# Graph layer with residual norm: one gather fewer, filler matmuls on TensorE between the two stages, three products on GpSimd and another order at the end

**Profile.** One profiled execution on the slowest core, in us unless ns is written; L12 is line 12 of the kernel. 1 busy time (PEld: TensorE's weight loads), 2 busy tenths in 40 slices (PEclk: granted clock), 3 DMA queues, 4 the chain that ended last, 5 costly groups with the idle time before them and its releaser, 6 DMA issues.

```text
span 810.3 us, 13731 instructions
## 1 busy us (share of the span) xinstructions
PE 662.4 (82%) x3362; PEld 393.7 (49%) x3362; DVE 718.7 (89%) x1268; ACT 658.2 (81%) x1234; POOL 589.2 (73%) x602
## 2 busy tenths in 40 slices
PE   1277887787777878886777887699999999999995
PEld 1244554444544444454444444356555565655554
DVE  4789999999999989898989888478999999999987
ACT  0577987887978877787777773499999999999996
POOL 7777777777777777777777775777777777777720
PEclk9999999999999988899989888699999999999997
DMA  6454444544445444444444434534444454444421
GB/s 104 56 137 111 107 105 104 130 116 106 104 104 129 117 104 104 104 104 105 104 104 104 102 80 126 155 99 143 137 138 139 136 149 125 150 136 138 125 66 63
DMA packets 143134, 92.51 MB, mean 114 GB/s; under 512 B 69749, under 2 KB 121159, under 8 KB 143067
## 3 DMA queue, kind: packets, MB, share of 16 engines
q1 hardware_dynamic: 117910, 65.58, 28.1%
q0 software_dynamic: 18816, 25.73, 15.8%
q10 hardware_dynamic: 6378, 0.90, 0.8%
HBM read 53.35 MB, written 39.84 MB: 115 GB/s over the span
## 4 chain that ended last, share of the span: by engine, by line
POOL 45%; ACT 26%; issue 23%; PE 3%; DVE 2%; DMA 1%; ACTq 1%; POOLq 0%; SPq 0%; DVEq 0%
POOL rows_in L556 45%; ACT state L1206 6%; ACT state L1173 6%; ACT same_bc L1190 5%; ACT work L1184 3%; ACT state L1178 3%; ACT z_log L1196 2%; PE psum L1061 1%; PE psum L1052 1%; DMA rows_in<-in_x_dram,src_idx 0%; PE psum L1069 0%; ACT z_inv L1199 0%; DMA src_slot<-in_src_dram 0%; PE psum L974 0%; DVE z_var L902 0%
## 5 line engine op out<-in xcount | busy, mean ns | idle before, releaser
L556 POOL DMA_INDIRECT rows_in<-in_x_dram,src_idx x368 | 347.9, 946 | 112.2 <-issue 111.6
L573 POOL DMA_INDIRECT agg<-seg_rows,pair_row x196 | 213.7, 1090 | 65.1 <-issue 58.8
L1124 ACT ACTIVATE off_p<-node_ids,minus_p 128x128 bf16<-128x128 bf16 x392 | 119.2, 389 | 27.9 <-issue 27.9
L974 PE MATMUL psum<-state,ident 128*128 128x512 f32 x98 | 68.5, 786 | 60.2 <-DVE state L770 60.2
L1052 PE MATMUL psum<-w_t,same_bc 128*128 128x64 f32 x784 | 99.9, 281 | 0.0
L1052 PEld LDWEIGHTS psum<-w_t,same_bc 128*128 128x128 f32 x784 | 92.9, 194 | 11.3 <-issue 11.3
L1061 PE MATMUL psum<-state,mean_w 128*128 128x512 f32 x196 | 95.9, 611 | 1.9 <-ACT state L1173 1.9
L886 DVE SCALAR_TENSOR_TENSOR same_bc<-psum,b_c,state 128x1024 f32<-128x1024 f32 (+1 forms) x50 | 63.0, 1262 | 25.6 <-ACT state L1208 25.6
L1117 ACT ACTIVATE psum<-psum 128x512 f32<-128x512 f32 x49 | 28.5, 582 | 69.9 <-PE psum L978 69.6
L770 DVE TENSOR_TENSOR_SCAN state<-same_bc,state,psum 128x512 f32<-128x512 f32 x49 | 62.2, 1270 | 19.5 <-PE psum L1018 19.3
L815 DVE TENSOR_SCALAR hot_c<-col_ids,dst_c 128x196 bf16<-128x196 bf16 x392 | 76.2, 287 | 1.6 <-issue 1.4
(11 more groups left out here) (187 smaller groups left out, 1274.9 us busy)
## 6 DMA issues: line engine op xcount, KB each, us to landing
seg_rows<-row_out SPq DMA_DIRECT2D x98, 256.0 KB, 2.9
rows_in<-in_x_dram SPq DMA_DIRECT2D x48, 256.0 KB, 2.8
out_dram<-row_out SPq DMA_DIRECT2D x48, 256.0 KB, 2.4
rows_in<-in_edge_attr_dram SPq DMA_DIRECT2D x91, 128.0 KB, 2.5
rows_in<-in_x_dram,src_idx POOLq DMA_INDIRECT x368, 2.5
agg<-seg_rows,pair_row POOLq DMA_INDIRECT x196
rows_in<-in_edge_attr_dram ACTq DMA_DIRECT2D x6, 128.0 KB, 4.6
seg_rows<-in_x_dram SPq DMA_DIRECT2D x1, 512.5 KB
```

The costliest lines, as they stand in the source:

```text
L556: nc.gpsimd.indirect_dma_start(out=x_src[:, slot, k, half, :], out_offset=None, in_=x, in_offset=bass.IndirectOffsetOnAxis(ap=which, axis= ...
L573: nc.gpsimd.indirect_dma_start(out=agg[:, j % AHEAD, 2 * q:2 * q + 2, :].rearrange("p k c -> p (k c)"), out_offset=None, in_=seg_rows[:, : ...
L974: t.matmul(drop_ps[:, s.slot % 2, :], ident[:, :], state[:, 0, late(s.slot)], start=True, stop=False, skip_group_check=True)
L1124: ins = a.activation(off_p[:, 2 * k + half, :], node_ids[:, :], ACT.Abs, bias=minus_p[:, bass.ds(h.j * G + k, 1), half])
```

**Timings so far.**

| What | Before |
|---|---|
| time, median of 3 runs | 812.36 us (811.62 to 812.39) |
| the profiled execution's own time | 812.1 us |
| its span in the profile | 810.3 us |
| busy: VectorE, TensorE, ScalarE, GpSimd | 718.7, 662.4, 658.2, 589.2 us |
| granted TensorE clock, 20 to 400 us | 0.94 |
| granted TensorE clock, 500 to 520 us | 0.62 |
| granted TensorE clock, 600 to 700 us | 1.00 |
| granted TensorE clock, 800 us to the end | 0.50 |

**Task.**

```python
# 50000 nodes and 50000 edges of 64 numbers; dst is sorted
msg   = relu(x[src] + edge_attr) + 1e-7
m     = segment_max(msg, dst)
e     = exp(msg - m[dst])
alpha = e / segment_sum(e, dst)[dst]
out   = segment_sum(alpha * msg, dst) + x           # 50000 x 64
h     = relu(layer_norm(out @ W1.T + b1) * g1 + be1) # 50000 x 128
y     = x + (h @ W2.T + b2)                          # 50000 x 64
result = (y - mean(y)) / sqrt(var(y) + 1e-5)
```

**Patch.** Six things are altered. (1) A gather whose 128 edges all lie behind the end of the list is not issued: `halves_of` gives 1 only for the last 128 places of edge step 48, which is the last gather of all. (2) `keep_clock` puts four (or eight) 128x128 matmuls, whose results nobody reads, on TensorE at places around the end of the edges, the first two blocks of the nodes and the last block. (3) The last product of node blocks 45, 46 and 47 is made by GpSimd in place of VectorE. (4) In block 48 the turned sums are copied on ScalarE, and the first layer runs on TensorE, ahead of block 47's squares and means. (5) The first piece of block 48's second layer goes into the other PSUM bank (`ot_ps`), without waiting until block 47's bank was read. (6) The waits on the products are split between two semaphores.

```diff
+        def halves_of(j, k):
+            return 2 if HALF + j * GROUP + k * P < E else 1
...
-        def y_of(i):
-            return y_ps if i == 0 else ot_ps
+        def y_of(s, i):
+            return ot_ps if s.known and s.j == NB - 1 and i == 0 else y_ps
...
 @block.gpsimd
                 for k in range(G):
-                    for half in range(2):
+                    for half in range(halves_of(j, k)):
...
+            for j in range(NB - POOLED - 1, NB - 1):        # POOLED = 3
+                pool.wait_ge(out_stored[(j - 4) % R], 16 * ((j - 4) // R + 1))
+                pool.wait_ge(zinv_made, j + 1)
+                nc.gpsimd.tensor_tensor(res[:, j % 4], z[:, j % 4], z_inv[:, j % 2].rearrange(
+                    "p (k a) -> p k a", a=1).broadcast_to((P, K, C)), ALU.mult).then_inc(pool_normed, 1)
...
 @block.vector, nodes, step -4
                     for i, _h, k in pieces(s):
+                        if s.known and NB - POOLED - 1 <= s.j < NB - 1:
+                            continue
...
 @block.tensor
+            def keep_clock(bank, n):
+                for i in range(4 * n):
+                    t.matmul(bank[:, i % 4 * P:i % 4 * P + P], ident[:, :], center[:, :], start=True, stop=True)
...
 edges, ahead of the wait for maxed
+                if s and s.known and s.j == NI - 1:
+                    pe.wait_ge(weighed, NI - 1)
+                    keep_clock(msg_ps[:, NI % 2, :], 1)
+                if q and q.known and q.j == NI - 1:
+                    keep_clock(msg_ps[:, NI % 2, :], 1)
...
 edges, behind the transposes of hold
+                if q and q.known and q.j >= NI - 2:
+                    keep_clock(msg_ps[:, NI % 2, :], 1)
...
                     for k in range(G):
-                        pe.wait_ge(gathered[n.slot][k], 32 * n.turn + 32)
+                        pe.wait_ge(gathered[n.slot][k], 32 * n.turn + 16 * (halves_of(n.j, k) if n.known else 2))
...
             pe.wait_ge(m_dve, MERGED)
+            keep_clock(y_ps, 1)
...
+            def first_layer(s):
+                pe.wait_ge(o_copied, s.j + 1)
+                wait(pe, h_scaled, s.j - 1)
+                for half in range(2):
+                    ins = t.matmul(h_ps[:, s.slot % 2, half, :], ...)
+                ins.then_inc(h_made, 1)
+                if s.known and s.j < 2:
+                    keep_clock(y_ps, 1)
...
 nodes, second layer
-                    wait(pe, z_made, s.j)
+                    if s.known and s.j == NB - 1:
+                        pe.wait_ge(hlog_made, NB + 1)
+                        keep_clock(var_ps[:, 0, :], 2)
                     for i, _h, k in pieces(s):
+                        if not (s.known and s.j == NB - 1 and i == 0):
+                            wait(pe, z_made, s.j)
...
+                s = slot.step(0)
+                if s and s.known and s.j == NB - 1:
+                    first_layer(s)
                 s = slot.step(-1)          # means of the squares, as before
...
                 s = slot.step(0)
-                if s:
-                    (first layer, as in first_layer)
+                if s and not (s.known and s.j == NB - 1):
+                    first_layer(s)
...
 @block.scalar, nodes
+                s = slot.step(0)
+                if s and s.known and s.j == NB - 1:
+                    turned_copy(s)         # wait o_turned and h_made, copy ot_ps to o_t
                 s = slot.step(-1)          # squares, as before
...
                 s = slot.step(0)
-                if s:
-                    (copy, as in turned_copy)
+                if s and not (s.known and s.j == NB - 1):
+                    turned_copy(s)
```

More of the change, by code:

```diff
@@ L107, in gnn_resnorm @@
     AHEAD = 4
+    POOLED = 3
     MERGED = 12
@@ L322, in gnn_resnorm @@
         normed = sem("normed")
+        pool_normed = sem("pool_normed")
         out_stored = [sem(f"out_stored{i}") for i in range(R)]
@@ L495, in _, with result_of @@
             sp.sem_inc(rows_ready, 1)
+            def result_of(s):
+                if s.known and NB - POOLED - 1 <= s.j < NB - 1:
+                    sp.wait_ge(pool_normed, s.j + POOLED + 2 - NB)
+                elif s.known and s.j == NB - 1:
+                    sp.wait_ge(normed, NB - POOLED + 1)
+                else:
+                    wait(sp, normed, s.j + 1)
             def nodes(slot):
@@ L508, in nodes @@
                 if s:
-                    wait(sp, normed, s.j + (2 if s.known and s.j == NB - 1 else 1))
+                    result_of(s)
                     if s.known and s.j == NB - 1:
@@ L907, in nodes @@
                         dve.wait_ge(y_made, s.j + 1 + i)
-                        v.tensor_tensor(z[:, s.slot % 4, k], y_of(i)[:, 0:n * C].rearrange("p (k c) -> p k c", k=n),
+                        v.tensor_tensor(z[:, s.slot % 4, k], y_of(s, i)[:, 0:n * C].rearrange("p (k c) -> p k c", k=n),
                                         x_in[:, s.slot, k], ALU.add).then_inc(z_made, 1)
@@ L1031, in _ @@
             pe.wait_ge(weighed, NI)
+            def first_layer(s):
+                pe.wait_ge(o_copied, s.j + 1)
+                wait(pe, h_scaled, s.j - 1)
+                for half in range(2):
+                    ins = t.matmul(h_ps[:, s.slot % 2, half, :], w1_t[half * C:half * C + C, :],
+                                   o_t[half * C:half * C + C, s.slot % 2, :], start=True, stop=True)
+                ins.then_inc(h_made, 1)
+                if s.known and s.j < 2:
+                    keep_clock(y_ps, 1)
             def nodes(slot):
@@ L1043, in nodes @@
                 if s:
-                    wait(pe, z_made, s.j)
+                    if s.known and s.j == NB - 1:
+                        pe.wait_ge(hlog_made, NB + 1)
+                        keep_clock(var_ps[:, 0, :], 2)
                     for i, _h, k in pieces(s):
+                        if not (s.known and s.j == NB - 1 and i == 0):
+                            wait(pe, z_made, s.j)
                         ks = range(*k.indices(K))
                         n = len(ks)
-                        t.matmul(y_of(i)[:, 0:n * C], ones_b[:, :], b2_part[:, :].rearrange("p (a c) -> p a c", a=1).broadcast_to((3, n, C)),
+                        t.matmul(y_of(s, i)[:, 0:n * C], ones_b[:, :], b2_part[:, :].rearrange("p (a c) -> p a c", a=1).broadcast_to((3, n, C)),
                                  start=True, stop=False, skip_group_check=True)
@@ L1051, in nodes @@
                         for a, m in enumerate(ks):
-                            ins = t.matmul(y_of(i)[:, a * C:(a + 1) * C], h_n[:, s.slot % 2, m % 2, m // 2 * P:(m // 2 + 1) * P],
+                            ins = t.matmul(y_of(s, i)[:, a * C:(a + 1) * C], h_n[:, s.slot % 2, m % 2, m // 2 * P:(m // 2 + 1) * P],
                                            w2_t[:, :], start=False, stop=(a == n - 1), skip_group_check=True)
                         ins.then_inc(y_made, 1)
+                s = slot.step(0)
+                if s and s.known and s.j == NB - 1:
+                    first_layer(s)
                 s = slot.step(-1)
@@ L1165, in _, with turned_copy @@
             act.dma_start(seg_rows[MID_ROW:MID_ROW + 2, :], mid_rows[:, :]).then_inc(mid_stored, 16)
+            def turned_copy(s):
+                act.wait_ge(o_turned, s.j + 1)
+                wait(act, h_made, s.j - 1)
+                a.activation(o_t[:, s.slot % 2], ot_ps, ACT.Copy).then_inc(o_copied, 1)
             def nodes(slot):
+                s = slot.step(0)
+                if s and s.known and s.j == NB - 1:
+                    turned_copy(s)
                 s = slot.step(-1)
@@ L1174, in nodes @@
                 s = slot.step(0)
-                if s:
-                    act.wait_ge(o_turned, s.j + 1)
-                    wait(act, h_made, s.j - 1)
-                    a.activation(o_t[:, s.slot % 2], ot_ps, ACT.Copy).then_inc(o_copied, 1)
+                if s and not (s.known and s.j == NB - 1):
+                    turned_copy(s)
                 s = slot.step(-4)
@@ L1192, in nodes @@
                 if s:
-                    wait(act, normed, s.j - 1)
+                    if s.known and s.j - 2 >= NB - POOLED - 1:
+                        act.wait_ge(pool_normed, s.j - 2 + POOLED + 2 - NB)
+                    else:
+                        wait(act, normed, s.j - 1)
                     for i, _h, k in pieces(s):
```

**Estimate beforehand.** Bound by engines waiting in a chain between edges and nodes and at the last block; the full TensorE and ScalarE middle only shifts. 0.8 + 2.6 - 0.3 + 0.2 = 3.3 us gives about 809.0, stated 808.8; range 806.8 to 811.2 us.

**Outcome.** The kernel needs nearly the same time, 0.27% more.

The change made the kernel slower: 814.01 us (median of 9 runs, 813.24 to 815.36) against 812.31 us (9 runs), a ratio of 1.0027 with a 95% interval of 1.0018 to 1.0036. The profiled execution took 814.99 us with a span of 813.2 us; it lies on the long side of its nine, so its 2.9 us of span over the kernel before are more than the 1.7 us of the medians.

A forecast was written before the change was run, and what follows sets the result against it.

The forecast's parts named there:

- block 47's product: At the last blocks: of this product's 0.68 us, about 0.5 us lies on the chain and is gained.
- the case against: Clock stays low despite fillers, which delay real work at half speed; GpSimd's products slow VectorE: 814.2 us; slower given 0.04.
- block 48's first layer: At the end: about 1.1 us, now ahead of block 47's means; full ScalarE passes on about 0.7 us as loss.
- the other gains at the end: Last block: second layer no longer holds VectorE up, 0.40 us; block 47's product off the chain, about 0.5 us.
- The third term of the end: Last block: its second layer no longer holds VectorE up, 0.40 us gained.
- the end, put at 0.2 us gained: Last blocks: gains of 0.40 and about 0.5 us, against about 0.7 us passed on by ScalarE, leave 0.2 us.
- The first half of the sum: From last edge gather to first node blocks: 0.8 us from the gather, 2.6 from the held clock, less 0.3.
- One gather fewer: Last edge step: rows land 1.24 us earlier, but VectorE was idle only 0.82 us before its scan; 0.8 us gained.
- The fillers: Between edges and nodes: holding TensorE's clock gains 2.6 us; 0.3 us off for fillers still running when real work is ready.
- The predicted mechanism: Between the stages: fillers keep TensorE from the lower clock, saving 0.95 us on block 0's first layer and 0.89 on its means.

**Why the prediction was wrong.**

The forecast was 808.8 us, 3.5 us faster, in a range of 806.8 to 811.2. Measured were 814.01 us, 1.7 us slower.

**The main cause was not in the prediction at all.** It counted the time that VectorE saves when GpSimd makes the last products of blocks 45 to 47, and never asked when GpSimd itself would be done: in its sum GpSimd's end costs nothing. GpSimd's closing drain (the DRAIN instruction that closes an engine's part of the program) ends 8.9 us behind its last instruction; before, that was a gather that ended at 775.4 us, and the drain was over at 784.3, hidden. The change made the last instruction a product that ended at 804.03 us, so the drain ended at 813.0, 3 us after the last store was seen (810.0). The span followed: 813.2 against 810.3 us. Three kernels show it. With all products back on VectorE the changed kernel took 811.05 us in place of 814.01. With only block 47's product back, 811.95 us: the drain then ended at 809.0, ahead of the last store. And the kernel before, with nothing added but a 128x8 product on GpSimd behind the last exponential, took 818.1 us, 5.9 us more.

**The gain from the products was a loss.** The prediction counted 0.5 us gained on VectorE's chain for block 47's product, and put GpSimd's slowing of VectorE only into the case against. From the first logarithm of the nodes to VectorE's last product the changed kernel took 286.40 us, and 285.36 with the products back on VectorE: 1.04 us lost, ahead of any drain. While GpSimd's product of 1.04 us runs, VectorE's centering, which reads two operands from SBUF, took 1.16, 1.36 and 1.28 us where it takes 0.69, 0.69 and 0.42 alone: 2.0 us in all, against the 0.68 us that each product spares VectorE. VectorE's sum with one input, which ran beside the first two products for 0.40 and 0.20 us, kept its 0.69 us. With two products left on GpSimd, and the drain hidden, the kernel was 0.9 us slower than with none by the medians; the intervals of the two ratios overlap. The Trainium skill says it beforehand, in "GPSIMD Engine Reference", section "Specifications": GpSimd shares its SBUF interfaces with VectorE and contends with VectorE instructions that have two SBUF inputs. The traces agree: 1.16 to 1.36 us against 0.42 to 0.69.

**The new order at block 48 was mis-sized.** The prediction let 0.7 of the 1.1 us of block 48's first layer pass on to ScalarE, and let the other gains at the end outweigh it. The first layer took its whole time out of ScalarE's: the logarithm of block 47 came 7.17 us behind that of block 46 instead of 5.96, a loss of 1.2 us, and with the products on VectorE the old order took 809.66 us where the new one took 811.05. Both engines were full there: in the kernel before TensorE was busy for all and ScalarE for 9.71 of the 10 us from 780 to 790. The third term of the end, the other PSUM bank, was right: 0.50 us gained, together with the last block's fillers, where 0.40 was counted. So the end, put at 0.2 us gained, lost 1.75 us up to VectorE's last product, and the drain came on top.

**The first half of the sum came out in part.** One gather fewer was to bring the scan of the last edge step 0.8 us forward. VectorE's wait before that scan is indeed gone, but it was 0.82 us in one trace of the gathers as before and 0.31 in the other (the kernel with the tiny product), so the 0.8 was partly luck of the trace it was read from. The times show no gain: without products, new order and the fillers between the stages, the kernel took 811.5 us, a ratio of 1.0001 with an interval of 0.9992 to 1.0010, which is at most 0.65 us faster, and the other bank with the last block's fillers makes 0.50 of that in the traces. The fillers were put at 2.3 us net: taking them out cost 1.8 us by the medians (809.66 to 811.5), 3.1 by the ratios to the kernel before on the same chip, 2.1 in the traces. The predicted mechanism is also what the traces show: the first layer of node block 0 took 1.13 us for 2.08 and its means 1.89 for 2.83, at a granted clock of 1.00 where it had been 0.50. Without the products and the new order the kernel takes 809.66 us. The terms that then remain of the sum, 0.8 for the gather, 2.3 for the fillers and 0.4 for the bank, make 3.5 us; 2.6 were measured by the medians, 3.0 by the ratio.

The strongest case against was given as 814.2 us, and the time is near that, but not for its main reason: it had the clock staying low, and the clock rose. Its other half, that GpSimd's products slow VectorE, held, with 1.0 us; the drain isn't in it, so that the number is so near is luck.

**What to carry to other kernels.**

Before work is moved to an idle engine at the end of a program, ask when that engine is finished, closing drain included, and not only when the work is. Look for the closing line's DRAIN rows in the trace: a span that ends microseconds after the last store, with a wait at the block's end, is an engine that finishes late; here GpSimd's last instruction had to end about 9 us before the last store was seen. Where two engines are both full, giving one piece of work precedence delays another by its whole length, so the gain behind it has to be larger than that.

**What the runs showed of the hardware.**

GpSimd's closing DRAIN ended about 8.9 us behind the end of GpSimd's last instruction in all seven traces: behind a gather in the kernel before (8.92), with all products on VectorE (8.90), with the old order too (8.91) and without the fillers between the stages (8.87), behind a product in the changed kernel (8.95), with two products (8.89) and with the tiny one (8.88). The drains' starts are given to a tenth, so differences of this size mean nothing. Neither the kind nor the size of that instruction mattered, nor that GpSimd had stood idle for 31.76 us ahead of the tiny product. Every one of these kernels issues hundreds of gathers from GpSimd; whether the drain is as long in a program without them wasn't tried, and what GpSimd does in that time no row shows. VectorE's drain in the changed kernel ended within 0.1 us of its last product (807.1 + 0.46 against 807.49).

VectorE's centering hardly moved while GpSimd's product ran. In all five cases of the changed kernel and of the one with two products it ended a fixed time behind the end of the product, 0.55 us for 128x512 and 0.28 for 128x256, whether the two had run side by side for 0.61, 0.81 or 1.00 us. Alone it takes 0.69 and 0.42 us, so in all that time it got only some 0.14 us of its work done.
